# Projection and mix stages: means, casts, variances and mixes issued in another order, with deeper buffers

### What is the reference?

```python
def _ln_c(v, eps=1e-06):
    m = jnp.mean(v, axis=1, keepdims=True)
    s = jnp.var(v, axis=1, keepdims=True)
    return (v - m) / jnp.sqrt(s + eps)

def _forward(x, w_in, w_out, bin_weights):
    ...
    x_proj = jnp.einsum('bchw,mc->bmhw', x, w_in)
    ...
    x_enh = jnp.einsum('bmhw,cm->bchw', x_enh, w_out)
    return x + x_enh

x = x + _L0_conv_ref(_ln_c(x), L0_conv_w_in, L0_conv_w_out, L0_conv_bin_weights)
t = _to_tokens(x)
t = t + _L0_ffn_ref(_ln_t(t), L0_ffn_Wr, ...)
```

### Which lines change?

In the projection stage the squares get eight buffers. PE now sums squares ahead of the casts of reciprocals of the image before, takes the next means behind those casts, and projects image b - 2 where it projected b - 1. ACT and DVE follow: the root is taken ahead of the split of the next means, and five chunks are scaled in front of the reciprocal instead of six. In the mix stage X and XE hold four images instead of three; mixes run two images ahead, in pairs between the steps of the norm; the next means stand behind the first four casts; the reciprocal moves to the end of DVE's body and the join of the reciprocal to the start of the next; and SyncE stores x1 of image b + 2 and loads image b + 4.

```diff
@@ -372,7 +372,7 @@
         w_in, eps = sb("w_in", [128, 32]), sb("eps", [128, 1])
         consts = consts + [(w_in[:, :], "w_in")]
         X, XN, PM = sb("X", [128, 4 * HW]), sb("XN", [128, 3 * HW]), sb("PM", [128, 2 * ROWS])
-        norm = TileNorm(nc, ctx, "p_norm", passed, signals, (0, 0), tables, banks[0][:, :], banks[1][:, :], [t[:, :] for t in banks[2:6]])
+        norm = TileNorm(nc, ctx, "p_norm", passed, signals, (0, 0), tables, banks[0][:, :], banks[1][:, :], [t[:, :] for t in banks[2:6]], NCH)
         const_loaded, set_done, x_loaded, s_stored, pm_stored = [sem(n) for n in
             ("const_loaded", "set_done", "x_loaded", "s_stored", "pm_stored")]
         pm_pe, pm_done, s_done = sem("pm_pe"), sem("pm_done"), sem("s_done")
@@ -460,14 +460,16 @@
                 def body(b, more):
                     for c in range(NCH):
                         norm.cast_mean(pe, b, c, mean_free(b))
+                    norm.variances(pe, b, range(4))
+                    for c in range(4):
+                        norm.cast_inverse(pe, b - 1, c, inverse_free(b - 1))
+                    norm.variances(pe, b, range(4, NCH))
+                    for c in range(4, NCH):
+                        norm.cast_inverse(pe, b - 1, c, inverse_free(b - 1))
                     if more:
                         means(b + 1)
-                    for c in range(4):
-                        norm.cast_inverse(pe, b - 1, c, inverse_free(b - 1))
-                    norm.variances(pe, b)
-                    for c in range(4, NCH):
-                        norm.cast_inverse(pe, b - 1, c, inverse_free(b - 1))
-                    project(b - 1)
+                    if b >= 2:
+                        project(b - 2)
 
                 means(0)
                 for c in range(NCH):
@@ -479,6 +481,7 @@
                 body(B - 1, False)
                 for c in range(NCH):
                     norm.cast_inverse(pe, B - 1, c, inverse_free(B - 1))
+                project(B - 2)
                 project(B - 1)
 
             @block.scalar
@@ -500,16 +503,17 @@
                 def body(b, more):
                     for c in range(NCH):
                         norm.squares(act, b, c, xn_part(b), lambda c: norm.wait_centred(act, b, c))
+                    norm.deviations(act, b, eps)
                     if more:
                         norm.split(act, b + 1, 0)
-                    norm.deviations(act, b, eps)
                     norm.split(act, b, 1)
+                    if b >= 2:
+                        read(b - 2)
 
                 norm.split(act, 0, 0)
                 body(0, True)
                 for b in range(1, B - 1):
                     body(b, True)
-                    read(b - 1)
                 body(B - 1, False)
                 read(B - 2)
                 read(B - 1)
@@ -543,9 +547,9 @@
 
                 def body(b, more):
                     centre(b)
-                    scale(b - 1, range(6))
+                    scale(b - 1, range(5))
                     norm.invert(dve, b)
-                    scale(b - 1, range(6, NCH))
+                    scale(b - 1, range(5, NCH))
                     if more:
                         norm.join(dve, b + 1, 0)
                     norm.join(dve, b, 1)
@@ -731,15 +735,18 @@
         tables, back32, consts = tile_tables(nc, ctx, "m_")
         w_out, eps = sb("w_out", [128, 128]), sb("eps", [128, 1])
         consts = consts + [(w_out[:, :], "w_out")]
-        X, TN, XE = sb("X", [128, 3 * HW]), sb("TN", [128, 3 * HW]), sb("XE", [128, 3 * ROWS])
+        X, TN, XE = sb("X", [128, 4 * HW]), sb("TN", [128, 3 * HW]), sb("XE", [128, 4 * ROWS])
         Y = [sb(f"Y{k}", [128, CH]) for k in range(4)]
         sums, total = sb("sums", [128, B * NCH]), sb("total", [128, B])
         norm = TileNorm(nc, ctx, "m_norm", passed, signals, (B, B), tables, banks[0][:, :], banks[1][:, :], [t[:, :] for t in banks[2:6]], NCH)
         const_loaded, set_done, loaded, x1_stored, tn_stored = [sem(n) for n in
             ("const_loaded", "set_done", "loaded", "x1_stored", "tn_stored")]
         y_pe, y_done, x1_done, total_done, total_stored = sem("y_pe"), sem("y_done"), sem("x1_done"), sem("total_done"), sem("total_stored")
-        third = lambda buf, b: buf[:, bass.ds((b % 3) * HW, HW)]
-        part = lambda buf, b: lambda c: buf[:, bass.ds((b % 3) * HW + c * CH, CH)]
+        image = lambda b: X[:, b % 4 * HW:(b % 4 + 1) * HW]
+        normed = lambda b: TN[:, b % 3 * HW:(b % 3 + 1) * HW]
+        x_part = lambda b: lambda c: chunk(image(b), c)
+        tn_part = lambda b: lambda c: chunk(normed(b), c)
+        rows = lambda b: slice(b % 4 * ROWS, (b % 4 + 1) * ROWS)
         ORDER = [chunk_of(g, w) for w in range(2) for g in range(4)]
 
         with nc.Block() as block:
@@ -750,44 +757,43 @@
                 sp.sem_inc(tn_stored, 48)
 
                 def load(b):
-                    sp.dma_start(third(X, b), batch_of(d["s"], b)).then_inc(loaded, 16)
+                    sp.dma_start(image(b), batch_of(d["s"], b)).then_inc(loaded, 16)
                     for g in range(4):
-                        sp.dma_start(XE[32 * g:32 * g + MID, bass.ds((b % 3) * ROWS, ROWS)],
+                        sp.dma_start(XE[32 * g:32 * g + MID, rows(b)],
                                      d["xe"][bass.ds(b, 1), :, g * ROWS:(g + 1) * ROWS].rearrange("a m n -> (a m) n")).then_inc(loaded, 16)
 
                 def store_x1(b):
                     sp.wait_ge(x1_done, b * NCH + NCH + 4)
                     passed(sp)
-                    sp.dma_start(batch_of(d["x1"], b), third(X, b)).then_inc(x1_stored, 16)
+                    sp.dma_start(batch_of(d["x1"], b), image(b)).then_inc(x1_stored, 16)
 
                 def store_tn(b):
                     norm.wait_out(sp, b, NCH - 1)
                     sp.wait_ge(tn_stored, b * 16 + 48)
                     passed(sp)
-                    sp.dma_start(batch_of(d["tn"], b), third(TN, b)).then_inc(tn_stored, 16)
+                    sp.dma_start(batch_of(d["tn"], b), normed(b)).then_inc(tn_stored, 16)
 
                 def next_load(b):
                     sp.wait_ge(x1_stored, b * 16 + 16)
                     norm.wait_centred(sp, b, NCH - 1)
-                    sp.wait_ge(loaded, b * 80 + 240)
-                    passed(sp)
-                    load(b + 3)
+                    sp.wait_ge(loaded, b * 80 + 320)
+                    load(b + 4)
 
                 load(0)
-                for b in (1, 2):
+                for b in range(1, 4):
                     sp.wait_ge(loaded, b * 80)
                     load(b)
                 store_x1(0)
-                next_load(0)
-                for b in range(1, B - 3):
-                    sp.wait_ge(x1_stored, b * 16)
-                    store_x1(b)
-                    next_load(b)
-                    store_tn(b - 1)
-                for b in range(B - 3, B):
-                    sp.wait_ge(x1_stored, b * 16)
-                    store_x1(b)
-                    store_tn(b - 1)
+                sp.wait_ge(x1_stored, 16)
+                store_x1(1)
+                for b in range(B):
+                    if b + 4 < B:
+                        next_load(b)
+                    if b + 2 < B:
+                        sp.wait_ge(x1_stored, b * 16 + 32)
+                        store_x1(b + 2)
+                    if b:
+                        store_tn(b - 1)
                 store_tn(B - 1)
                 sp.wait_ge(total_done, 1)
                 sp.dma_start(d["total"], total[:, :]).then_inc(total_stored, 16)
@@ -806,7 +812,7 @@
                     pe.wait_ge(y_done, b * NCH + i + 1)
                     passed(pe)
                     on = slice(32 * (i % 4), 32 * (i % 4) + MID)
-                    nc.tensor.matmul(banks[6 + i % 2][:, :], w_out[on, :], half_image(XE[on, bass.ds((b % 3) * ROWS, ROWS)], i // 4),
+                    nc.tensor.matmul(banks[6 + i % 2][:, :], w_out[on, :], half_image(XE[on, rows(b)], i // 4),
                                      start=True, stop=True).then_inc(y_pe, 1)
 
                 def mean_free(b):
@@ -829,32 +835,36 @@
 
                 def means(b):
                     pe.wait_ge(x1_done, b * NCH + NCH + 4)
-                    norm.means(pe, b, part(X, b))
-
-                def body(b, more):
-                    for c in range(NCH):
+                    norm.means(pe, b, x_part(b))
+
+                for b in range(2):
+                    for i in range(NCH):
+                        mix(b, i)
+                    if b == 0:
+                        means(0)
+                def mixes(b, some):
+                    for i in some:
+                        if b < B:
+                            mix(b, i)
+
+                for b in range(B):
+                    for c in range(4):
                         norm.cast_mean(pe, b, c, mean_free(b))
-                        if more:
-                            mix(b + 1, c)
```

(105 more changed lines are left out.)

### What does the profiler show before the change?

The page is one execution under the profiler, slowest core; times in us unless marked ns, Lnnn a source line. Parts: engine busy times, 40 slices in busy tenths (PEclk is TensorE's granted clock), DMA queues, the critical chain, the costliest instruction groups (busy, mean ns, idle before and its releaser), DMA issues. The chain is left out here.

```text
span 3658.5 us, 67013 instructions
## 1 busy us (share of the span) xinstructions
PE 3166.6 (87%) x27077; PEld 1711.9 (47%) x27136; DVE 1684.6 (46%) x2348; ACT 1527.2 (42%) x2263; POOL 810.3 (22%) x694
## 2 busy tenths in 40 slices
PE   5655676399999985999997879999999999999999
PEld 1155422255555542566665434546463545545444
DVE  5724256567677541111112254545454645545453
ACT  3411244167776661111223334545453444445433
POOL 2410232134444421111110112121212111121221
PEclk7767666699999985999998889999999999999999
DMA  5421364313334323777777311313132231313000
GB/s 187 154 75 23 121 257 196 157 46 138 147 147 164 153 115 123 187 212 214 214 207 236 123 56 52 127 46 128 51 104 81 76 109 41 110 43 125 12 12 23
DMA packets 192538, 438.59 MB, mean 120 GB/s; under 512 B 33341, under 2 KB 100157, under 8 KB 183741
## 3 DMA queue, kind: packets, MB, share of 16 engines
q1 hardware_dynamic: 192356, 436.20, 35.9%
HBM read 247.40 MB, written 188.75 MB: 119 GB/s over the span
## 5 line engine op out<-in xcount | busy, mean ns | idle before, releaser
L2113 DVE TENSOR_TENSOR d_hid_scaled<-d_hid_scaled,d_ps 128x512 f32<-128x512 f32 x512 | 331.3, 684 | 605.7 <-PE d_ps L1800 553.6
L1789 PE MATMUL d_ps<-d_hid_scaled,d_w 128*128 128x512 f32 x1024 | 526.4, 596 | 8.0 <-DVE d_X L2119 3.8
L1974 ACT ACTIVATE d_hid_scaled<-d_ps,d_b 128x512 f32<-128x512 f32 x512 | 349.9, 686 | 382.0 <-PE d_ps L1778 375.6
L1517 PE MATMUL c_ps<-c_pad,c_weight 32*32 32x512 f32 x13824 | 475.2, 601 | 26.2 <-ACT c_pad L1469 18.9
L1517 PEld LDWEIGHTS c_ps<-c_pad,c_weight 32*32 32x32 f32 x13824 | 287.1, 103 | 214.1 <-issue 129.7
L1776 PE MATMUL d_ps<-d_tnh,d_w1h 128*128 128x512 f32 x512 | 296.5, 579 | 9.2 <-ACT d_hid_scaled L1974 9.2
L1148 PE MATMUL b_ps<-b_hid,b_w2s 128*128 128x512 f32 x512 | 261.6, 595 | 0.0
L2061 POOL CAST d_tnh<-d_TN 128x512 fp32r<-128x512 f32 x64 | 39.9, 623 | 972.7 <-PE d_ps L1778 935.4
L1578 DVE COPY c_pad<-c_P 128x1024 f32<-128x1024 f32 x48 | 33.4, 696 | 414.9 <-PE c_ps L1517 379.2
L1789 PEld LDWEIGHTS d_ps<-d_hid_scaled,d_w 128*128 128x128 f32 x1024 | 195.5, 191 | 44.5 <-DVE d_hid_scaled L2113 2.3
L1469 ACT ACTIVATE c_pad<-c_P 128x1024 f32<-128x1024 f32 x48 | 51.8, 1080 | 392.7 <-PE c_ps L1517 372.0
(11 more groups left out here) (270 smaller groups left out, 5858.7 us busy)
## 6 DMA issues: line engine op xcount, KB each, us to landing
scratch_qkv<-b_qkv SPq DMA_DIRECT2D x64, 768.0 KB, 3.5
c_P<-scratch_qkv SPq DMA_DIRECT2D x192, 256.0 KB, 4.7
scratch_agg<-c_out SPq DMA_DIRECT2D x192, 256.0 KB, 5.0
d_buf<-scratch_qkv SPq DMA_DIRECT2D x96, 512.0 KB, 4.4
d_buf<-scratch_agg SPq DMA_DIRECT2D x96, 512.0 KB, 3.8
p_X<-in_x SPq DMA_DIRECT2D x8, 2048.0 KB, 7.5
scratch_s<-p_X SPq DMA_DIRECT2D x8, 2048.0 KB, 6.3
m_X<-scratch_s SPq DMA_DIRECT2D x8, 2048.0 KB, 7.7
```

The source lines that it names most:

```text
L1517: end = nc.tensor.matmul(ps[on(i), k * QUADS + h, :].rearrange("p (b r w) -> p b r w", b=2, w=HB), weight[k][on(q), 2 * r + x, on(h)], pad ...
L1789: nc.tensor.matmul(moe_bank, w2[:, e, :], scaled[n % 3][:, :], start=False, stop=(e == E - 1)).then_inc(moe_pe, 1)
L1974: nc.scalar.activation(hid[n % 3][:, :], hid_bank(n), ACT.Gelu, bias=b1[:, n % E:n % E + 1]).then_inc(hid_done, 1)
L2113: nc.vector.tensor_tensor(scaled[n % 3][:, :], hid[n % 3][:, :], spread_bank(n), ALU.mult).then_inc(scaled_done, 1)
```

### What were the times without the change?

| | |
|---|---|
| profiled execution, its own time | 3660.29 us |
| its span | 3658.5 us |
| PE busy | 3166.6 us (87% of the span) |
| DVE busy | 1684.6 us (46%) |
| ACT busy | 1527.2 us (42%) |
| POOL busy | 810.3 us (22%) |
| projection stage | 0 to about 211 us |
| mix stage | about 429 to 646 us |
| 120 to 150 us: PE, DVE, ACT, POOL busy | 20.02, 22.07, 12.29, 13.30 us of 30, 184 GB/s |
| 540 to 580 us: PE, DVE, ACT, POOL busy | 32.43, 23.10, 21.51, 20.00 us of 40, 250 GB/s |
| one image in the mix: DVE reciprocal, ACT root | 3.35, 0.69 us |
| one chunk: centre or scale on DVE, square or read on ACT, sum on POOL | 0.69, 0.63, 1.25 us |

### Faster or slower?

Faster: a run takes 1.5% less time than it did.

The kernel after took 3609.72 us (median of four runs, 3604.53 to 3613.95), the kernel before 3663.5 us (median of four, 3657.81 to 3671.19; three of them are the runs that gave 3659.25 us). The ratio is 0.9851 with a 95% interval of 0.9826 to 0.9877: 1.5% or about 54 us faster.

A forecast was written before the change was run, and what follows sets the result against it. The prediction took chains of waits repeated for eight images, with no engine full, to bound both stages. Gains of 24 us in the projection and 20 us in the mix gave 3615 us, range 3596 to 3638 us.

The forecast's parts named there:

- The direction: Whole kernel: faster by over 0.3% with chance 0.92, within 0.3% 0.05, slower by over 0.3% 0.03.
- the cycle of an image in the projection stage: Projection stage, images whose input is already there: centring, scaling, reciprocal, joins and handovers add up to 16.5 us, before 21.8 us.
- The load cycle in the projection stage: Projection stage from image 4 on: means, projection, read, store issue and load set the pace, about 20.3 us per image.
- Means and projection: Projection stage, terms of the cycle from image 4 on: means 3.3 us and projection 3.6 us per image.
- The four stores of the projection: Projection stage, term of the cycle from image 4 on: issuing four stores ahead of a load takes 3.7 us.
- The square buffers: Projection stage: all eight squares run without waiting for a buffer; no size of its own was given.
- The other images and the tail of the projection stage: Projection stage: first image gains 2 us, two images 5.3 each, the last 7, and the tail loses 2.
- The mix: Mix stage: an image takes about 21 us instead of 24.5 us, and the stage gains 20 us.
- the start: Mix stage, beginning: loses 4 to 5 us, since image 1 is mixed before image 0 is cast.
- the images with mixes: Mix stage: five bodies of about 21 us each gain 18 us.
- The last two: Mix stage, the two last images, without mixes: gain some 7 us more.
- The forecast wait of about 5 us: Mix stage, after four scalings: wait for the last four casts, behind the variances and last pair of mixes, about 5 us.

### Why the time fell by 54 us, and where the prediction was right and wrong

**The main cause.** The projection stage, 211.3 us long before, is a chain of waits repeated for eight images; no engine in it is full. In each image ScalarE waits for a square buffer (4.8 us in one of them), TensorE takes the sums for the next mean (means) ahead of the casts that VectorE waits for, and projects the last image in front of the next casts. The change takes these three out of the chain, and the end of the stage, measured in kernels to which they were given one on another, shows each of them:

| projection stage | ends at | step |
|---|---|---|
| before | 211.30 us | |
| eight buffers for the squares | 194.78 us | -16.5 us |
| and new order of the sums of squares, early root, five scalings first | 193.90 us | -0.9 us |
| and next means behind the casts of the reciprocals | 181.69 us | -12.2 us |
| and projection of image b - 2 instead of b - 1 (the change) | 169.76 us | -11.9 us |

The steps are not a fixed price list. With all else new and only the squares back at four buffers the stage ended at 174.72 us, 5.0 us later: once the first four sums stand right behind the casts of the mean, they free their buffers early. With the new projection stage alone the kernel took 3619.01 us against 3660.98 us, so this stage gives some 42 of the 54 us. The mix stage became 13.7 us shorter. With the new mix stage alone the kernel gained 6 us (2 to 11 by the interval) though the stage was 13.8 us shorter; part of the difference lies in unchanged stages, and the rest was not found.

After the change VectorE is busy for 15.25 of the 16.39 us of an image in the projection stage (before: 16 of 21.8 to 22.7 us), so what is left there is nearly all VectorE's own work.

**The direction, and the cycle of an image in the projection stage: right.** The prediction added centring, scaling, reciprocal, joins and handovers, all on the path through VectorE, to 16.5 us for an image whose input is there (the five terms as written make 16.85). Measured: 16.4 us in four images in a row. The 21.8 us taken for an image before is the shorter of two: in the kernel before the middle images took 21.8 and 22.6 us in turn, and the second one 23.6 us.

**The load cycle in the projection stage: wrong, and the largest error.** It was forecast that from image 4 on the late stores of the projection would hold up the next load, with 20.3 us per image, and so a gain of 1.7 us for each of four images. From the first cast of the mean of an image to that of the next, the measure of the prediction, these four took 16.4, 16.4, 16.6 and 18.3 us and gained 21.2 us together instead of 6.8. The cycle is there, but its terms were too large:

- Means and projection were taken at 3.3 and 3.6 us, from stretches with a granted clock of 0.50 to 0.59, all or mostly at 1.2 GHz. In three images in a row they ran at 2.4 GHz in 1.92 and 1.90 us.
- The four stores of the projection were taken at 3.7 us of issue, as the trace before had it. They stood 2 us behind a 2 MB store there. In the kernel after this store was issued 6 us or more earlier, and the four issues took 1.73 us.
- From start of the means to issue of the load these make 7.7 us instead of 11.9, and the loads landed 7.3 to 8.5 us later: 15.0 to 16.2 us, under the 16.4 us of the chain through VectorE, though at most by little. The load of image 5 landed about 0.2 us ahead of its means.

Only the last load, of image 7, was late. Its cycle had the slower means of the forecast: the means of image 6 took 3.26 us, mostly at 1.2 GHz, and the load was issued 8.9 us behind their start instead of 7.7. DMA and PE rows of the kernel after, timeline:

```profile
108.94 3.26 PE L226 MATMUL p_ps<-p_X,p_ones 128*32 128x512 f32 x16
...
117.80 0.36 SPq L394 DMA_DIRECT2D p_X<-in_x  x1
118.29 0.34 SPq L400 DMA_DIRECT2D scratch_s<-p_X  x1
...
126.81 3.64 PE L226 MATMUL p_ps<-p_X,p_ones 128*32 128x512 f32 x16 [1.19 <-DMA p_X<-in_x]
```

A 2 MB store was issued 0.5 us behind the load, the load took 9.0 us to land, and the means waited 1.19 us: the wait that was forecast for four images came once. Whether the clock or the store behind it made it late was not taken apart: the clock adds 1.3 us to the cycle, and the landing took 0.5 to 1.7 us more than that of the three loads before.

The clock was not the same in every image of one and the same order. In the windows view, the image whose means took 3.26 us had TensorE at 1.2 GHz from its first cast up to them, with PE busy for 9.70 of 10.80 us and no wait of PE above 2.3 us in it or just before it; the image before had the full clock at its means and its projection:

```profile
98.14:108.94 10.80, 9.70 (x33) 3.29 (x33) 9.55 (x15) 5.50 (x9) 5.24 (x5) 0.50 0.73 250
108.94:112.02 3.08, 3.08 (x17) 0.79 (x20) 3.08 (x2) 0.00 (x0) 3.08 (x4) 0.56 1.03 436
```

**The square buffers: no price of their own.** The prediction said that all eight squares would run without waiting, but named the means and the projection, 3.2 and 3.6 us per image, as what the change takes out. Given to the kernel before and nothing else, the eight buffers moved the end of the stage by 16.5 us. The sum of the new cycle holds no wait for them, so the forecast time did not suffer from it, but the account of where the gain lies did: the order of means and projection makes 24.1 of 41.5 us.

**The other images and the tail of the projection stage: right within 2 us.** Expected were gains of 2 us in the first image, 5.3 each in the next two and 7 in the last, and a loss of 2 us behind it. By the same measure, casts to casts, it was 2.5, 12.6 for the two together and 6.2 us, and a loss of 1.0 us.

**The mix: 20 us expected, 13.7 us measured; the terms that were mis-sized are the start and the images with mixes.** The start cost 10.3 us up to the first reciprocal, not 4 to 5. In the rows of the kernel after, the casts of image 0 wait until image 1 is mixed, so that centring starts 7.1 us later in the stage than before, and its last four casts wait for the means of image 1, for which VectorE stands idle for 6.3 us. The five images with mixes took 22.0 us each instead of the forecast 21 (before 24.8) and gave 13.7 us instead of 18. The last two gave 10.3 us instead of 7. The forecast wait of about 5 us between the fourth and the fifth scaling was there, 3.4 and 4.1 us in two images looked at, but it is not worth its length: with the last casts moved ahead of the variances it was gone, and the stage took 222.25 us instead of 220.54 us, because, as its rows have it, the chain over the last mixes and GpSimd's sums to the next means is as long.

**The sum.** 24 + 20 us were forecast and 41.5 + 13.7 us came, less 2.5 us of an unchanged stage. The direction was right by its mechanism. That the time, 3609.7 us, came within 6 us of the 3615 us forecast is in part luck: an error of 17 us in one stage stood beside one of 6 us the other way, in a range wide enough for either.

**Left open.** The mix stage got four image buffers, mixes two images ahead, other places for means and reciprocal, and another order of loads and stores in one step; which of them shortens its images from 24.8 to 22.0 us was not tried. Whether the scatter of the unchanged stages is chance or follows from each kernel was not tried. With the projection put back one image the stage was 11.9 us longer, yet the whole took 3610.01 us, no more than after; half of it is made up by unchanged stages in the profile, and the rest lies within the intervals of the two ratios (0.9843 to 0.9876 and 0.9826 to 0.9877).

### What carries over to other kernels?

In a chain that repeats per image, write down the steps between one marker and its next, and give each other cycle (load, buffer, queue) its own sum; the longest sets the pace, and shortening any step of it helps only down to the next. Take a duration for the sum from rows in the state in which the step will run, and where the rows show two, carry both: the issue of four stores went from 3.7 to 1.7 us with the large store before it 6 us ahead instead of 2, and the same means took 1.92 us in one image and 3.26 us in another of the same order. A buffer that frees a wait early can be worth as much as a reordering, and the two overlap, so test each alone and each taken away.

### What did the hardware show that was not expected?

The issue of four small stores on SyncE's queue took 1.73 us with no large store in the 6 us before them and about twice as long directly behind a 2 MB store, in one and the same kernel. Timeline of the kernel after:

```profile
92.06 0.34 SPq L400 DMA_DIRECT2D scratch_s<-p_X  x1
...
98.05 1.73 SPq L406 DMA_DIRECT2D scratch_pm<-p_PM  x4
...
161.41 0.35 SPq L400 DMA_DIRECT2D scratch_s<-p_X  x1
161.95 3.88 SPq L406 DMA_DIRECT2D scratch_pm<-p_PM  x4
```

It is 4.06 us with the projection one image back, where the large store goes out 1.1 us ahead, and 3.73 us in the kernel before, where it goes out 2.2 us ahead. It is not so behind every large transfer: in the mix stage of the kernel after, four 64 KB loads right behind a 2 MB load were issued in 2.04 to 2.22 us. The Trainium skill, page "Perfetto Trace Analysis", section "DMA Instruction — HWDGE (DVE, Sync)", says that the profiled time of such an instruction covers the wait for the descriptor generator and the generation, not the movement of the data, and that engines may start consuming when the buffer is full. The rows agree that it is not the movement (a 2 MB transfer is issued in 0.34 us and lands 6.3 us later); that a filled buffer behind the large store makes the small ones slower fits, but no run here shows it.

The unchanged Fourier stage, with 2048 PE instructions in every kernel, took 193.40 us in one profile and 202.12 us in another. The windows view of the stage, with four squares and with the projection stage alone (columns as above):

```profile
174.72:368.12 193.40, 122.11 (x2048) 120.12 (x2048) 64.51 (x37) 30.73 (x20) 0.00 (x0) 0.77 0.15 28
```

```profile
169.00:371.12 202.12, 127.98 (x2048) 125.99 (x2048) 64.52 (x37) 30.74 (x20) 0.00 (x0) 0.74 0.15 27
```

DVE and ACT agree to 0.01 us; PE's busy time differs by 5.9 us, at a mean granted clock of 0.77 and 0.74. The stage differs by 8.7 us, so TensorE's busy time is not all of it. A change of 5 us in one stage can hide in the time of the whole and is safer read in the stage itself.
